# A token-mixing and expert kernel on one core: repeating weight loads, an earlier statistics instruction, and a shorter normalisation chain

## The chip, the core and the metric

The kernel runs on one core of a Trainium2 chip. The metric is the device time of one launch in microseconds (us), as the median of several runs. The profile is one further execution of the same program, taken by the hardware profiler.

## What is computed

The input x has 512 x 512 rows of 128 channels in float32. The reference, cut to what matters here:

```python
x = x + conv(_ln_c(x))          # _ln_c: (v - mean) / sqrt(var + 1e-6) over the 128 channels
t = x.reshape(512, 512, 128)
t = t + ffn(_ln_t(t))           # _ln_t: the same with 1e-5

# conv
a = sigmoid((x @ Wa1 + ba1) * (x @ Wa2 + ba2))      # 16 channels
b = sigmoid((x @ Wb1 + bb1) * (x @ Wb2 + bb2))
g = sigmoid(x @ Wg + bg)
z = einsum('bikc,bkjc->bijc', a, b)
return g * (_ln(z, ln2_g, ln2_b) @ Wz + bz)

# ffn: logits over 64 experts, a softmax over the tokens, the 8 best tokens of each expert
logits = x @ gate_w.T + gate_b
vals, idx = top_k(softmax(logits, axis=tokens), 8)
```

The rest of the ffn (two expert products of the 8 pooled tokens, and a scatter-add) is the kernel's tail and is not touched.

## The kernel before

It is written engine by engine: each engine has its own list of instructions, and semaphores order them across engines. Nothing reorders a list, so a wait holds everything behind it on its engine.

**Head.** SyncE's queue (SP) and ScalarE's queue load weights. The expanded Wz (`wz_raw`) and the two columns of the second normalisation (`ln2_col`) have to stand 8 times over the 128 partitions, 16 partitions each; a loop of `GT` = 8 on ScalarE's queue issues three transfers a turn (lines 642 to 645). SP issues 14 further weight transfers (lines 392 to 401) and, behind them, the input tiles (line 410). VectorE and TensorE wait for all of them (`weights_in`, lines 775 and 1295) and then prepare the weights.

**First stage** (`body1` on each engine). The work unit is a group of 8 tiles of 128 x 128. There are 256 groups, in chunks of 16 that form the body of a hardware loop; two groups with a common chain form a pair, 128 in all. For each group VectorE makes the statistics of the 8 tiles (`bn_stats`, line 868). In every even group it also runs the chain of the pair before (`norm_op`, lines 826 to 841): operations 0 to 12 on 128 x 16 numbers, one between two statistics, that lead from the statistics to the root of the inverse variance (`norm1[:, par, 0]`). Operation 3 (line 835) makes the mean. Operation 12 is line 813. Operation 13 (line 841) makes minus the mean times the root (`norm1[:, par, 1]`) and stands at the start of the next, odd group. It signals `norm_ready`. GpSimd waits for that and normalises 7 tiles of each group in place, as x times root plus the second column (line 524); VectorE does the eighth tile (line 912). TensorE transposes the tiles (line 1324), ScalarE moves them out of PSUM (line 673), TensorE projects them (line 1327), ScalarE makes gates and products (lines 664, 668, 681), and VectorE multiplies the two projections (line 863). In 4 of every 16 groups, all of them even, VectorE also copies turned `a` out of PSUM (line 924), behind operation 12.

**Second stage** (`body2`). Again 256 groups, 8 to a loop body. VectorE multiplies the gate with the projected z in two halves (line 1015, which signals `gated_low`, and line 1023). GpSimd adds x to each half (line 590, which signals `y_low`, and line 592). Four groups later come the logits of a group: VectorE takes the 8 largest of each row (`V.max`, line 1031) and their places (`V.max_index`, line 1035, two instructions in the trace: a load of the values and the search). The search waits for the maximum (`max_done`), and ScalarE's exponential (line 745) waits for the search. In odd groups VectorE then scales 8 tiles of logits (line 1044). Behind that it makes the statistics of the group's 8 tiles (line 1050); the first waits for `y_low`, the fifth for `y_ready`. In even groups the operations of a second chain (`root2_op`) stand between the statistics; its third operation is line 822. GpSimd has two more pieces of work in every 4 groups: sums over z (lines 548 and 551) and the normalised z (lines 568 and 572).

Of the kernel before, what the change touches and what calls it, by code (L numbers as in the profile page):

```python
# [9 lines left out]
ALU = mybir.AluOpType  # L10
# [4 lines left out]
CZ = 128  # L15
C = 16
# [15 lines left out]
GT = 8  # L32
# [9 lines left out]
CH1 = 13  # L42
# [10 lines left out]
def build(nc, x, Wa1, ba1, Wa2, ba2, Wb1, bb1, Wb2, bb2, ln2_g, ln2_b, Wg, bg, Wz, bz,  # L53
# [32 lines left out]
    with ctx:  # L86
# [300 lines left out]
        WEIGHT_DMAS = 5 + 4 + 1 + 2 + 1 + 1 + 3 * GT  # L387
# [109 lines left out]
        def _(pool):  # L497
# [17 lines left out]
            def body1(r):  # L515
                for u in range(U1):
# [6 lines left out]
                    for t in range(GT - 1):  # L523
                        norm = G.tensor_scalar(x_in[:, s, t], x_in[:, s, t], norm1[:, par, 0, i + t:i + t + 1],  # L524
                                               norm1[:, par, 1, i + t:i + t + 1], ALU.mult, ALU.add)
                        if t == HT - 1:
                            norm.then_inc(xn_low, 1)
# [111 lines left out]
        def _(act):  # L639
            A = nc.scalar  # L640

            for j in range(GT):
                act.dma_start(wz_raw[j * C:(j + 1) * C, :], Wz).then_inc(weights_in, 16)
                act.dma_start(ln2_col[j * C:(j + 1) * C, 0:1], ln2_g.unsqueeze(1)).then_inc(weights_in, 16)
                act.dma_start(ln2_col[j * C:(j + 1) * C, 1:2], ln2_b.unsqueeze(1)).then_inc(weights_in, 16)
# [126 lines left out]
        def _(dve):  # L772
# [53 lines left out]
            def norm_op(i, par, base):  # L826
# [7 lines left out]
                elif i == 3:  # L834
                    V.scalar_tensor_tensor(mean, tmp1[:, 0], 0.5, st[:, :, 4], ALU.mult, ALU.add).then_inc(chain1, 1)
                elif i == 4:
                    spread_op(3, st, tmp1, EPS_C, 2).then_inc(chain1, 1)
                elif i < 13:
                    root_op(i - 5, tmp1[:, 1], y, tmp1[:, 3], tmp1[:, 2]).then_inc(chain1, 1)
                else:  # L840
                    V.scalar_tensor_tensor(mean, mean, -1.0, y, ALU.mult, ALU.mult).then_inc(norm_ready, 1)  # L841

            def body1(r):
                for u in range(U1):
# [33 lines left out]
                    else:  # L878
                        chain(13)
# [30 lines left out]
                    if valid(m):  # L910
                        dve.wait_ge(norm_ready, (r * (U1 // 2) + v // 2) + 1)
                        V.tensor_scalar(x_in[:, v % NX1, GT - 1], x_in[:, v % NX1, GT - 1],
                                        norm1[:, v // 2 % 2, 0, v % 2 * GT + GT - 1:v % 2 * GT + GT],
                                        norm1[:, v // 2 % 2, 1, v % 2 * GT + GT - 1:v % 2 * GT + GT],
                                        ALU.mult, ALU.add).then_inc(xn_own, 1)
# [68 lines left out]
            def body2(r, h, rr):  # L984
                for u in range(U2):
# [40 lines left out]
                    if valid(m):  # L1026
# [4 lines left out]
                        V.max(out=cand[:, b, s, 0:K], in_=psum[:, 6, :]).then_inc(max_done, 1)  # L1031
                    if valid(m):
# [13 lines left out]
                    bn = valid(n)  # L1046

                    def stats(t):
# [465 lines left out]
```

## Time and profile before

| what | value |
|---|---|
| time, median of 3 runs | 2855.85 us (2851.41 to 2858.16) |
| the profiled execution's own time | 2850.01 us |
| its span from the first to the last instruction | 2848.3 us |
| granted TensorE clock, mean of the span | 0.963 |
| busy: TensorE, VectorE, ScalarE, GpSimd | 2449.9, 2471.4, 1572.0, 1836.3 us |
| the 16 DMA engines | 268 GB/s on the mean |

The busy time of an engine counts its instructions and not the semaphore waits between them. A duration of a VectorE instruction covers its passage through the engine's pipe, so two instructions that do not wait for each other overlap in the trace; the distance from one start to the next is what a slot costs. In the timeline, the last field in brackets is idle time of the engine ahead of the row and what ended it. A row marked with xN merges N instructions that follow one another.

### The profile page before, as it was taken

To read this page: it belongs to the slowest core of one execution; us is meant where nothing else is said; L and a number is where in the kernel's file an instruction comes from. 1 tells how busy PE (TensorE), PEld (TensorE's weight loads), DVE (VectorE), ACT (ScalarE), POOL (GpSimd) and SP (SyncE) were. 2 spreads that over 40 slices of the span, in tenths; PEclk is the share of its full clock that TensorE was granted. 3 is DMA by queue.
4 is the path that set the end of the run, shared out by engine and by line. 5 is a ranking of instruction groups with operands and counts; after the bars stand their busy time and mean duration, and the time that the engine had idled before them with its cause. 6 is when DMAs were issued, how large, how long until landed. Compare 5 with 4: busy or idle time off the path is not lost. (4 is left out here: it accounts for less than half of the span.)

```text
span 2848.3 us, 74950 instructions
## 1 busy us (share of the span) xinstructions
PE 2449.9 (86%) x16595; PEld 2031.7 (71%) x16595; DVE 2471.4 (87%) x9763; ACT 1572.0 (55%) x4032; POOL 1836.3 (64%) x2714
## 2 busy tenths in 40 slices
PE   5999999999999995898998888889998989988816
PEld 4888888888888883677776676667776767766614
DVE  6999999999999981799999889899998999999941
ACT  3877777777777771354554444455544445545410
POOL 4888888888888782565666555566655656655530
PEclk9999999999999998999999999999999999999957
DMA  5988888888888874788887787778888888889916
GB/s 168 278 283 269 285 279 276 277 270 265 281 278 274 273 251 131 245 295 275 292 289 272 268 276 271 274 268 287 292 271 274 283 269 290 288 301 369 361 34 241
DMA packets 276377, 763.53 MB, mean 268 GB/s; under 512 B 45594, under 2 KB 78812, under 8 KB 275932
## 3 DMA queue, kind: packets, MB, share of 16 engines
q1 hardware_dynamic: 246988, 740.20, 77.2%
q10 hardware_dynamic: 28560, 19.35, 2.3%
q8 instruction: 104, 1.70, 0.2%
q14 instruction: 213, 1.74, 0.2%
q0 software_dynamic: 512, 0.53, 0.1%
HBM read 472.00 MB, written 287.97 MB: 267 GB/s over the span
## 5 line engine op out<-in xcount | busy, mean ns | idle before, releaser
L524 POOL TENSOR_SCALAR arena<-arena 128x128 f32<-128x128 f32 x1792 | 858.3, 493 | 203.1 <-DVE arena L841 203.1
L1327 PE MATMUL psum<-w_all,arena 128*128 128x192 f32 x4096 | 911.3, 328 | 0.1
L590 POOL TENSOR_TENSOR arena<-arena 128x512 f32<-128x512 f32 x256 | 326.3, 1275 | 569.4 <-DVE arena L1015 376.5
L1327 PEld LDWEIGHTS psum<-w_all,arena 128*128 128x128 f32 x4096 | 631.3, 194 | 39.5 <-ACT arena L673 0.4
L1324 PE MATMUL psum<-ident,arena 128*128 128x128 f32 x2048 | 570.0, 279 | 80.2 <-POOL arena L524 47.9
L736 ACT ACTIVATE arena<-psum 128x1024 f32<-128x1024 f32 x256 | 267.1, 1043 | 475.7 <-PE psum L1408 466.2
L1050 DVE BATCH_NORM_STATS2 arena<-arena 128x6 f32<-128x128 f32 x2048 | 502.7, 281 | 7.4 <-POOL arena L590 5.0
L868 DVE BATCH_NORM_STATS2 arena<-arena 128x6 f32<-128x128 f32 x2048 | 506.3, 279 | 0.4 <-issue 0.3
L1408 PE MATMUL psum<-w_exp,arena 128*128 128x64 f32 x4096 | 489.7, 273 | 0.0
L1408 PEld LDWEIGHTS psum<-w_exp,arena 128*128 128x128 f32 x4096 | 482.3, 193 | 0.0
L1369 PE MATMUL psum<-arena 64*128 64x512 f32 x1024 | 299.3, 662 | 142.8 <-DVE arena L1023 140.7
L664 ACT ACTIVATE arena<-psum 128x512 f32<-128x512 f32 x512 | 306.6, 599 | 159.4 <-PE psum L1327 143.8
L1324 PEld LDWEIGHTS psum<-ident,arena 128*128 128x128 f32 x2048 | 288.5, 141 | 134.4 <-POOL arena L524 74.9
L1393 PEld LDWEIGHTS psum<-ident,arena 128*128 128x128 f32 x2048 | 238.5, 145 | 131.6 <-POOL arena L590 39.1
L592 POOL TENSOR_TENSOR arena<-arena 128x512 f32<-128x512 f32 x256 | 324.4, 1267 | 0.0
L1393 PE MATMUL psum<-ident,arena 128*128 128x128 f32 x2048 | 296.5, 284 | 31.7 <-ACT arena L736 16.0
L673 ACT ACTIVATE arena<-psum 128x512 f32<-128x512 f32 x512 | 309.2, 604 | 10.2 <-PE psum L1324 10.2
L1356 PEld LDWEIGHTS psum<-b_flat,arena 128*128 128x128 f32 x1024 | 194.1, 200 | 147.9 <-issue 109.3
L1356 PE MATMUL psum<-b_flat,arena 128*128 (+1 forms) x1024 | 269.1, 409 | 32.5 <-DMA arena<-aT_dram 28.3
L729 ACT ACTIVATE arena<-psum,arena 128x64 f32<-128x64 f32 x1024 | 223.0, 328 | 65.9 <-PE psum L1400 21.9
L745 ACT ACTIVATE psum<-psum,arena 128x512 f32<-128x512 f32 x256 | 169.5, 662 | 131.0 <-DVE arena L1035 121.5
L668 ACT ACTIVATE arena<-psum 128x256 f32<-128x256 f32 x512 | 197.4, 386 | 79.6 <-DVE arena L863 69.3
(187 smaller groups left out, 3250.7 us busy)
## 6 DMA issues: line engine op xcount, KB each, us to landing
arena<-in_x_dram SPq DMA_DIRECT2D x512, 512.0 KB, 5.2
gate_dram<-arena SPq DMA_DIRECT2D x256, 512.0 KB, 5.7
arena<-gate_dram SPq DMA_DIRECT2D x256, 512.0 KB, 5.8
out_dram<-arena SPq DMA_DIRECT2D x256, 512.0 KB, 3.3
arena<-aT_dram SPq DMA_DIRECT2D x128, 256.0 KB, 5.5
aT_dram<-arena SPq DMA_DIRECT2D x64, 256.0 KB, 2.5
b_flat<-in_L_ffn_weight_dram ACTq DMA_DIRECT2D x64, 256.0 KB, 6.3
b_flat<-in_L_ffn_weight_dram SPq DMA_DIRECT2D x32, 512.0 KB, 11.4
```

Of the source, the lines that this page charges most:

```text
L524: norm = G.tensor_scalar(x_in[:, s, t], x_in[:, s, t], norm1[:, par, 0, i + t:i + t + 1], norm1[:, par, 1, i + t:i + t + 1], ALU.mult, ALU ...
L590: G.tensor_tensor(yg[:, s, 0:HT], yg[:, s, 0:HT], xg[:, s, 0:HT], ALU.add).then_inc(y_low, 1)
L592: G.tensor_tensor(yg[:, s, HT:GT], yg[:, s, HT:GT], xg[:, s, HT:GT], ALU.add).then_inc(y_ready, 1)
L664: A.activation(g_out[:, v % 4, half * HT:(half + 1) * HT].rearrange("p (b t) c -> p b t c", b=2), banks[:, :, :, 4 * C:], ACT.Sigmoid).the ...
L673: A.activation(xT1[:, half], psum[:, half, :], ACT.Copy, bias=1.0).then_inc(xt_ready, 1)
L868: last = V.bn_stats(st1[:, u // 2 % 2, u % 2 * GT + t], x_in[:, u % NX1, t])
L1050: last = V.bn_stats(st2[:, u // 2 % 2, u % 2 * GT + t], yg[:, u % NX, t])
L1324: xt = PE.transpose(psum[:, half, t * P:(t + 1) * P], x_in[:, u % NX1, half * HT + t], ident[:, :])
L1327: pr = PE.matmul(psum[:, 2 + 2 * half + t // 2, at:at + 4 * C + CZ], xT1[:, half, t * P:(t + 1) * P], w_all[:, :], start=True, stop=True)
L1356: last = PE.matmul(psum[:, bank, 0:SLAB], at_in[:, slot, k], ba_all[:, k, c, z_cols(slab)], start=(k == 0), stop=(k == KB - 1))
L1393: last = PE.transpose(psum[:, 2 + t // HT, t % HT * P:(t % HT + 1) * P], yg[:, v % NX, t], ident[:, :])
L1408: last = PE.matmul(psum[:, 4 + v % 2, t * E:(t + 1) * E], yT[:, t * P:(t + 1) * P], w_exp[:, :], start=True, stop=True)
```

## The change

It does three things.

1. The 24 loads on ScalarE's queue become 3, each with a source that repeats over the 8 blocks of 16 partitions.
2. In the first stage operation 3 makes minus the mean, and the tiles are normalised as (x + minus the mean) times root. Operation 13 is gone: the chain has 13 operations, and operation 12 signals `norm_ready`.
3. In the second stage the first statistics of a group, with its wait for `y_low`, stands between the maximum and the search for its places, instead of behind the search and the scaled logits.

```diff
-CH1 = 13
+CH1 = 12
...
-        WEIGHT_DMAS = 5 + 4 + 1 + 2 + 1 + 1 + 3 * GT
+        WEIGHT_DMAS = 5 + 4 + 1 + 2 + 1 + 1 + 3
...
-                        norm = G.tensor_scalar(x_in[:, s, t], x_in[:, s, t], norm1[:, par, 0, i + t:i + t + 1],
-                                               norm1[:, par, 1, i + t:i + t + 1], ALU.mult, ALU.add)
+                        norm = G.tensor_scalar(x_in[:, s, t], x_in[:, s, t], norm1[:, par, 1, i + t:i + t + 1],
+                                               norm1[:, par, 0, i + t:i + t + 1], ALU.add, ALU.mult)
...
-            for j in range(GT):
-                act.dma_start(wz_raw[j * C:(j + 1) * C, :], Wz).then_inc(weights_in, 16)
-                act.dma_start(ln2_col[j * C:(j + 1) * C, 0:1], ln2_g.unsqueeze(1)).then_inc(weights_in, 16)
-                act.dma_start(ln2_col[j * C:(j + 1) * C, 1:2], ln2_b.unsqueeze(1)).then_inc(weights_in, 16)
+            act.dma_start(wz_raw, Wz.unsqueeze(0).to_broadcast([GT, C, CZ])).then_inc(weights_in, 16)
+            act.dma_start(ln2_col[:, 0:1], ln2_g.unsqueeze(1).unsqueeze(0).to_broadcast([GT, C, 1])).then_inc(weights_in, 16)
+            act.dma_start(ln2_col[:, 1:2], ln2_b.unsqueeze(1).unsqueeze(0).to_broadcast([GT, C, 1])).then_inc(weights_in, 16)
...
                 elif i == 3:
-                    V.scalar_tensor_tensor(mean, tmp1[:, 0], 0.5, st[:, :, 4], ALU.mult, ALU.add).then_inc(chain1, 1)
+                    V.scalar_tensor_tensor(mean, tmp1[:, 0], -0.5, st[:, :, 4], ALU.mult, ALU.subtract).then_inc(chain1, 1)
                 elif i == 4:
                     spread_op(3, st, tmp1, EPS_C, 2).then_inc(chain1, 1)
-                elif i < 13:
-                    root_op(i - 5, tmp1[:, 1], y, tmp1[:, 3], tmp1[:, 2]).then_inc(chain1, 1)
                 else:
-                    V.scalar_tensor_tensor(mean, mean, -1.0, y, ALU.mult, ALU.mult).then_inc(norm_ready, 1)
+                    root_op(i - 5, tmp1[:, 1], y, tmp1[:, 3], tmp1[:, 2]).then_inc(chain1 if i < 12 else norm_ready, 1)
...
                         chain(0, 1)
-                    else:
-                        chain(13)
...
                         V.max(out=cand[:, b, s, 0:K], in_=psum[:, 6, :]).then_inc(max_done, 1)
+                    bn = valid(n)
+
+                    def stats(t):
...
+                    if bn:
+                        dve.wait_ge(y_low, n + 1)
+                    stats(0)
                     if valid(m):
                         dve.wait_ge(max_done, m + 1)
...
-                    if bn:
-                        dve.wait_ge(y_low, n + 1)
                     if u == 2:
                         finish(0)
                     if u == 3:
                         finish(6)
-                    stats(0)
                     chain(2)
```

The tile that VectorE normalises itself (line 912) changes in the same way as GpSimd's.

On VectorE, at the boundary from an even to an odd group of the first stage, without the copy of line 924. Before:

```order
L912 TENSOR_SCALAR arena<-arena 128x128 [waits norm_ready]
L813 SCALAR_TENSOR_TENSOR arena<-arena 128x16 [waits chain1]
L841 SCALAR_TENSOR_TENSOR arena<-arena 128x16 [waits chain1]
L868 BN_STATS arena<-arena 128x6 [waits x_loaded5]
L868 BN_STATS arena<-arena 128x6 x7
```

And now, where the lines after the chain have lower numbers (line 813 is 812, 868 is 865, 912 is 907):

```order
L907 TENSOR_SCALAR arena<-arena 128x128 [waits norm_ready]
L812 SCALAR_TENSOR_TENSOR arena<-arena 128x16 [waits chain1]
L865 BN_STATS arena<-arena 128x6 [waits x_loaded5]
L865 BN_STATS arena<-arena 128x6 x7
```

The operation that waited for line 813 is gone, and the statistics follow line 813 directly.

On VectorE, an odd group of the second stage. Before:

```order
L1015 TENSOR_TENSOR arena<-psum,arena 128x512 [waits h_psum,g_loaded1]
L813 SCALAR_TENSOR_TENSOR arena<-arena 128x16 [waits chain2]
L1023 TENSOR_TENSOR arena<-psum,arena 128x512
L1031 MAX arena<-psum 128x8 [waits lt_psum]
L1035 MAX_INDEX arena<-arena,psum 128x8 [waits max_done]
L1044 TENSOR_TENSOR arena<-psum,arena 128x512 [waits l_psum,lt_psum,chain2]
L1050 BN_STATS arena<-arena 128x6 [waits y_low]
L1050 BN_STATS arena<-arena 128x6 x3
L1050 BN_STATS arena<-arena 128x6 [waits y_ready]
```

And now (the statistics are line 1031 of the changed kernel, the maximum 1026, the search 1041, the scaled logits 1050):

```order
L1010 TENSOR_TENSOR arena<-psum,arena 128x512 [waits h_psum,g_loaded1]
L812 SCALAR_TENSOR_TENSOR arena<-arena 128x16 [waits chain2]
L1018 TENSOR_TENSOR arena<-psum,arena 128x512
L1026 MAX arena<-psum 128x8 [waits lt_psum]
L1031 BN_STATS arena<-arena 128x6 [waits y_low]
L1041 MAX_INDEX arena<-arena,psum 128x8 [waits max_done]
L1050 TENSOR_TENSOR arena<-psum,arena 128x512 [waits l_psum,lt_psum,chain2]
L1031 BN_STATS arena<-arena 128x6 x3
L1031 BN_STATS arena<-arena 128x6 [waits y_ready]
```

The wait for GpSimd's add has moved ahead of the search and of the scaled logits.

## Rows read from the trace of the kernel before

**Rows 1.** Busy us (instructions) of PE, PEld, DVE, ACT, POOL in the two stages.
```profile
25.00:1060.00 1035.00, 956.29 (x6323) 861.26 (x6324) 965.61 (x4409) 782.85 (x1770) 854.17 (x1784) 1.00 0.84 270
...
1200.00:2715.00 1515.00, 1343.41 (x9048) 1059.88 (x9046) 1411.90 (x5047) 746.49 (x2157) 896.42 (x825) 0.97 0.84 288
```
**Rows 2.** Timeline of the head (start us, us): ScalarE's queue, SP's queue, VectorE.
```profile
0.83 0.42 ACTq L643 DMA_DIRECT2D arena<-in_L_conv_Wz_dram  x1
...
12.30 0.54 ACTq L645 DMA_DIRECT2D arena<-in_L_conv_ln_b_dram  x1
...
6.57 0.43 SPq L401 DMA_DIRECT2D arena<-in_L_conv_bz_dram  x1
7.12 0.84 SPq L410 DMA_DIRECT2D arena<-in_x_dram  x2
...
18.62 0.29 DVE L777 TENSOR_SCALAR arena<-arena 128x128 f32<-128x128 f32 x1 [18.62 <-DMA arena<-in_L_conv_ln_b_dram]
```
**Rows 3.** DMA issues: count, KB each, median us from issue to landing.
```profile
arena<-in_x_dram SPq DMA_DIRECT2D x512, 512.0 KB, 5.2
...
arena<-arena SPq DMA_DIRECT2D x1, 4.5 KB, 1.7
```
**Rows 4.** Timeline of the first stage, VectorE, a pair boundary without the copy.
```profile
611.15 0.17 DVE L813 SCALAR_TENSOR_TENSOR arena<-arena 128x16 f32<-128x16 f32 x1
611.47 0.17 DVE L841 SCALAR_TENSOR_TENSOR arena<-arena 128x16 f32<-128x16 f32 x1
611.56 0.86 DVE L868 BATCH_NORM_STATS2 arena<-arena 128x6 f32<-128x128 f32 x4
```
**Rows 5.** The same, a pair boundary with the copy.
```profile
591.88 0.16 DVE L813 SCALAR_TENSOR_TENSOR arena<-arena 128x16 f32<-128x16 f32 x1
592.16 0.69 DVE L924 COPY arena<-psum 128x512 f32<-128x512 f32 x1
592.77 0.17 DVE L841 SCALAR_TENSOR_TENSOR arena<-arena 128x16 f32<-128x16 f32 x1
592.85 0.48 DVE L868 BATCH_NORM_STATS2 arena<-arena 128x6 f32<-128x128 f32 x2
```
**Rows 6.** GpSimd's 14 tiles behind rows 4; TensorE's waits, 100 to 1060 us.
```profile
611.85 6.71 POOL L524 TENSOR_SCALAR arena<-arena 128x128 f32<-128x128 f32 x14 [1.21 <-DVE arena L841]
...
PE psum L1324 <- POOL arena L524: 35.2, 66, 0.9
```
**Rows 7.** Timeline, VectorE: chain operations beside GpSimd's tiles and behind their end.
```profile
617.44 0.28 DVE L806 TENSOR_TENSOR arena<-arena 128x16 f32<-128x16 f32 x1
...
617.87 0.28 DVE L808 SCALAR_TENSOR_TENSOR arena<-arena 128x16 f32<-128x16 f32 x1
...
618.66 0.18 DVE L810 SCALAR_TENSOR_TENSOR arena<-arena 128x16 f32<-128x16 f32 x1 [0.30 <-issue]
...
618.98 0.18 DVE L812 SCALAR_TENSOR_TENSOR arena<-arena 128x16 f32<-128x16 f32 x1
```
**Rows 8.** Timeline of the second stage, an odd group: VectorE, then GpSimd's first add.
```profile
1773.51 0.69 DVE L1031 MAX8 arena<-psum 128x8 f32<-128x512 f32 x1
1774.35 0.09 DVE L1035 MATCH_VALUE_LOAD arena<-arena,psum 128x8 f32 x1
...
1775.62 1.64 DVE L1050 BATCH_NORM_STATS2 arena<-arena 128x6 f32<-128x128 f32 x8
...
1773.09 1.27 POOL L590 TENSOR_TENSOR arena<-arena 128x512 f32<-128x512 f32 x1 [4.29 <-DVE arena L1015]
```
**Rows 9.** The even group behind it: VectorE, then GpSimd's two adds.
```profile
1779.47 0.09 DVE L1035 MATCH_VALUE_LOAD arena<-arena,psum 128x8 f32 x1
...
1780.35 0.86 DVE L822 SCALAR_TENSOR_TENSOR arena<-arena 128x16 f32<-128x16 f32 x1
...
1778.68 1.26 POOL L590 TENSOR_TENSOR arena<-arena 128x512 f32<-128x512 f32 x1
1779.90 1.27 POOL L592 TENSOR_TENSOR arena<-arena 128x512 f32<-128x512 f32 x1
```

More of the change, by code:

```diff
@@ L912, in body1 @@
                         V.tensor_scalar(x_in[:, v % NX1, GT - 1], x_in[:, v % NX1, GT - 1],
+                                        norm1[:, v // 2 % 2, 1, v % 2 * GT + GT - 1:v % 2 * GT + GT],
                                         norm1[:, v // 2 % 2, 0, v % 2 * GT + GT - 1:v % 2 * GT + GT],
-                                        norm1[:, v // 2 % 2, 1, v % 2 * GT + GT - 1:v % 2 * GT + GT],
-                                        ALU.mult, ALU.add).then_inc(xn_own, 1)
+                                        ALU.add, ALU.mult).then_inc(xn_own, 1)
                     if even:
@@ L1031, in body2 @@
                         V.max(out=cand[:, b, s, 0:K], in_=psum[:, 6, :]).then_inc(max_done, 1)
+                    bn = valid(n)
+                    def stats(t):
+                        if bn:
+                            last = V.bn_stats(st2[:, u // 2 % 2, u % 2 * GT + t], yg[:, u % NX, t])
+                            if t == GT - 1:
+                                last.then_inc(ybn_done, 1)
+                    if bn:
+                        dve.wait_ge(y_low, n + 1)
+                    stats(0)
                     if valid(m):
@@ L1045, in body2 @@
                                         root.unsqueeze(2).to_broadcast([P, GT, E]), ALU.mult).then_inc(logit_ready, 1)
-                    bn = valid(n)
-                    def stats(t):
-                        if bn:
-                            last = V.bn_stats(st2[:, u // 2 % 2, u % 2 * GT + t], yg[:, u % NX, t])
-                            if t == GT - 1:
-                                last.then_inc(ybn_done, 1)
-                    if bn:
-                        dve.wait_ge(y_low, n + 1)
                     if u == 2:
```

## The prediction

> **What bounds the kernel now.** I read the busy time by stretch first [rows 1]. The reader is to see two long stages that look alike: in the first stage (25 to 1060 us) VectorE is busy 965.6 of 1035 us and TensorE 956.3, with GpSimd at 854.2; in the second (1200 to 2715 us) VectorE is busy 1411.9 of 1515 us and TensorE 1343.4. VectorE is the fullest engine in both, and its list of instructions is fixed, so a slot that goes there is worth its length unless another engine takes the place. The timeline of the head comes next, then one pair boundary of the first stage, then one odd and one even group of the second, each on VectorE and on GpSimd side by side.
>
> **The head.** Today VectorE's first instruction starts at 18.62 us, released by a small transfer of the ScalarE queue [rows 2]. That queue issues 24 small transfers from 0.83 us on, the last at 12.30 us. The change leaves three. No row shows a transfer that repeats its source over 128 partitions. The nearest are today's own, 0.42 to 0.54 us an issue, and SP's input tiles, which also fill 128 partitions and take 0.84 us for two [rows 2]; even at twice that, three are issued by 0.83 + 3 x 0.9 = 3.5 us. At the other end they take what all 24 take now. Then the last of the setup's transfers is SP's own, issued at 6.57 us [rows 2]. It is small; a small transfer of that queue lands in 1.7 us, a 512 KB one in 5.2 us [rows 3]. So VectorE starts between 8.3 and 11.8 us; I take 9.1, since 0.5 KB is near the small row. Everything behind it moves together: the first input tile is issued right behind SP's last and is there before the statistics start, some 7 us later. **Gain 9.5 us**, bounds 6.8 to 10.3; if the repeating form is as slow as all 24, nothing, and a loss only if it were slower than that, which no row suggests.
>
> **First stage, one instruction fewer per pair.** There are 128 pairs of groups. The chain of 14 small operations on VectorE loses its last one (line 841), which today waits for the one before it (line 813). What the pair loses depends on what lies between the two, and there are two forms.
> In 64 pairs nothing lies between [rows 4]: line 813 starts at 611.15, line 841 at 611.47, the next statistics at 611.56. A statistics instruction that needs nothing of the chain follows 0.09 us behind; a dependent one follows 0.32 us behind. Without line 841 the statistics move up by 0.32 us: 64 x 0.32 = 20.5 us.
> In the other 64 a copy out of PSUM (line 924) fills the wait [rows 5]: only the slot from 592.77 to 592.85 goes, 64 x 0.08 = 5.1 us. But there GpSimd is released by line 813 instead of by line 841, 592.77 - 591.88 = 0.89 us earlier relative to VectorE's work. GpSimd starts 0.38 us behind its release and works 6.71 us on 14 tiles [rows 4, 6]. While it works, until 611.85 + 6.71 = 618.56, a chain operation plus a statistics instruction takes 0.43 us (617.44 to 617.87); once it has stopped, 0.32 (618.66 to 618.98) [rows 7]. Starting 0.89 us earlier it ends two such steps earlier: 2 x 0.11 = 0.22 us, 64 x 0.22 = 14.1 us.
> Together 39.7 us, 0.31 of the 8.09 us that a pair takes (1035 us over 128). What could be late next: GpSimd needs 6.71 us of a pair that becomes 7.78, so it still waits for VectorE. TensorE has 1035 - 956.3 = 78.7 us of idle time [rows 1], of which 35.2 us are waits for GpSimd, whose tiles now come earlier with VectorE [rows 6]. That covers 39.7 us on the whole, but not in every stretch, so I give back 4. **Gain 35.7 us**, bounds 11.5 (only the slot of 0.09 us, 128 times) and 45 (0.35 per pair, if GpSimd's earlier end helps the other 64 a little too). The multiply-add of each tile on GpSimd, 1792 times, and on VectorE, 256 times, becomes an add-multiply with the same operands and sizes. I take no cost; no row has that order of operations, so the price may be anything from a small gain to a loss, and the last rival is about it. The earlier operation of line 835 only changes sign and costs the same.
>
> **Second stage, a statistics instruction between maximum and index.** Of 256 groups, each now has its first statistics ahead of the index search. The aim is visible in an odd group [rows 8]: the maximum starts at 1773.51, is 0.69 us long, and the index's first part starts only at 1774.35, a hole of 0.15 us. A statistics instruction takes a slot of 0.19 us (eight of them span 1.64, the last 0.28 long). If its data were there, it would be free. But its data is GpSimd's first half-tile add (line 590), and that ends at 1773.09 + 1.27 = 1774.36. The wait for it now stands ahead of the index search, the scaled logits (line 1044) and all that VectorE has behind them. The index then starts at 1774.36 + about 0.03 + 0.19 = 1774.58 instead of 1774.35, and the second statistics 1.27 us behind that, at 1775.85; today it starts at 1775.62 + 0.19 = 1775.81. So an odd group loses 0.04 us: 128 x 0.04 = **+5 us**.
> In every other even group the add is later still, because GpSimd has sums of z in front of it [rows 9]: the add ends at 1778.68 + 1.26 = 1779.94, the index would start at 1780.17 instead of 1779.47, and the chain operation behind it (line 822) would come up at 1780.35 - 0.19 + 0.70 = 1780.86. That looks like a loss of 0.5 us in 64 groups. But today line 822 takes 0.86 us where its like take 0.18 beside an idle GpSimd [rows 7], and it ends at 1781.21, as GpSimd's second add ends (1779.90 + 1.27 = 1781.17): it is held until GpSimd is through. It would be held to that same end at 1780.86 too. So I take these groups at nothing, covered by line 822's hold; without that cover they cost 0.5 x 64 = 32 us. In the remaining even groups no sums of z stand in front, the add is nearly on time, and line 822 comes up while the second add runs, so again nothing. The index is also later for ScalarE's exponential, by 0.2 to 0.7 us, and the transposes of the next logits stand behind that; but nearly a whole group lies before the next maximum, so I count nothing for it. **Second stage: +5 us**, bounds -5 and +37.
>
> **Sum.** -9.5 - 35.7 + 5 = -40.2 us. The profiled execution took 2850.0 us and would take 2809.8. It stands 5.8 us below the median of the runs, 2855.85; taken from the median, the forecast is **2815.6 us**. A measurement of this kernel can tell about 0.2% from no change, 5.7 us.
>
> **The rivals.**
> 1. *The wait costs nothing of its own.* If VectorE could not have started the statistics earlier in any case, because an instruction starts only when the one ahead is through its pipe, then line 841 is worth its slot alone: 128 x 0.09 = 11.5 us. Sum -9.5 - 11.5 + 5 = -16, **2840 us**. Against it: 0.32 us behind a producer and 0.09 us behind one that is not, in the same three rows [rows 4]. By the Trainium skill, "VectorE: DVE Perf Modes", section on the DRAIN that cannot be avoided, a semaphore between two VectorE operations costs nothing extra, because the next one waits for the pipe to empty anyway. The trace here does not agree: instructions of 0.17 us start 0.09 us apart. Chance 0.07.
> 2. *The hoisted wait is not absorbed.* Line 822 is held for some other reason than GpSimd's add, so the late add costs VectorE its 0.5 us in 64 even groups: +32 on top, -40.2 + 32 = -8, **2848 us**. For it: the add is plainly late there. Against it: the end of line 822 meets the end of GpSimd's add within 0.04 us. Chance 0.07.
> 3. *The head does not get shorter.* The repeating transfers take as long as the 24 did, or SP's last lands late: -30.7, **2825 us**. Chance 0.05. This is the way in which the change would not do what it says.
> 4. *GpSimd becomes the bound (slower).* If its add-multiply takes longer than its multiply-add by x per tile, its 14 tiles take 6.71 + 14x. From x = 0.10 us on, that is more than today's 8.09 us of a pair, and the stage is slower than before. With x = 0.15 us a pair takes 8.81: (8.81 - 8.09) x 128 = 92 us, less 4.5 of the other parts, **2943 us**. For it only that no row shows the new order; against it, that the number of operands and of elements is the same. Chance 0.03.
>
> **How the numbers follow.** Forecast 0.78, rivals 0.07, 0.07, 0.05, 0.03. The forecast's own range: best case -10.3 - 45 - 5 = -60 would be 2796, all of it at once is unlikely, so 2800; worst with 6.8 in the head and half-way between 11.5 and 35.7 in the first stage, -6.8 - 23.6 + 5 = -25, 2830. The stated range reaches up to the first rival, **2800 to 2840**; the second and the fourth lie outside. Faster by over 0.2%: forecast, rivals 1, 2 and 3, less the mixtures of them that cancel: 0.91. Within 0.2%: 0.05, rivals 1 and 2 together or a mild form of 4. Slower: 0.04.
>
> **What would show it.** Right: VectorE's first instruction near 9 us; no instruction between line 813's successor and the statistics, which start 0.09 us behind it; pairs shorter by about 0.3 us in either form; GpSimd's tiles still at 0.48 us; in the second stage an idle of about 0.2 to 0.3 us ahead of the first statistics in odd groups, put down to GpSimd's add, and the held chain operation shorter in the even groups where the add is late, with the same group length. Wrong: tiles of over 0.55 us on GpSimd, pairs shorter by no more than 0.1 us, or a second stage longer by 20 us or more.

## The result, and the profile after

The changed kernel takes 2846.37 us, the kernel before 2855.53 us beside it on the same chip: ratio 0.997, interval 0.996 to 0.9979. It is faster by 0.3%, where 1.4% was forecast, and lies outside the range of 2800 to 2840. The profiled execution after took 2839.65 us (before 2850.01). By VectorE's first and last instructions of each part, in us (the 7.0 us of weight preparation behind VectorE's first instruction are the same in both and left out):

```
part                                  before   after   forecast   measured
up to VectorE's first instruction       18.6     8.6      -9.5      -10.0
first stage, first to last statistics 1025.8  1013.5     -35.7      -12.3
between the stages                     103.6   102.6       0         -1.0
second stage, groups 0 to 191         1180.5  1170.4  }            -10.1
second stage, slab 6 (192 to 223)      193.0   206.8  } +5         +13.8
second stage, slab 7 (224 to 255)      180.5   186.9  }             +6.4
the rest                               139.3   142.2       0         +2.9
```

The busy time of the same two stretches as in [rows 1], 10 us earlier, in the same columns:

```profile
15.00:1050.00 1035.00, 963.00 (x6384) 866.80 (x6384) 961.54 (x4286) 782.62 (x1793) 853.03 (x1792) 1.00 0.85 274
1190.00:2705.00 1515.00, 1363.82 (x8950) 1067.79 (x8949) 1377.08 (x4996) 738.46 (x2130) 884.55 (x814) 0.95 0.82 284
```

GpSimd still needs 853 us for its 1792 tiles: the new order of addition and multiplication costs nothing. The head, in the timeline of ScalarE's queue and VectorE, against [rows 2]:

```profile
0.84 1.25 ACTq L642 DMA_DIRECT2D arena<-in_L_conv_Wz_dram  x1
2.11 0.61 ACTq L643 DMA_DIRECT2D arena<-in_L_conv_ln_g_dram  x1
2.75 0.60 ACTq L644 DMA_DIRECT2D arena<-in_L_conv_ln_b_dram  x1
...
8.58 0.29 DVE L776 TENSOR_SCALAR arena<-arena 128x128 f32<-128x128 f32 x1 [8.58 <-DMA arena<-in_L_conv_bz_dram]
```

Three issues of 0.6 to 1.25 us, and VectorE is now released by SP's own last transfer, as the forecast had it. The two forms of a pair boundary, VectorE's timeline, against [rows 4, 5]:

```profile
209.57 0.17 DVE L812 SCALAR_TENSOR_TENSOR arena<-arena 128x16 f32<-128x16 f32 x1
209.65 0.86 DVE L865 BATCH_NORM_STATS2 arena<-arena 128x6 f32<-128x128 f32 x4
...
239.91 0.17 DVE L812 SCALAR_TENSOR_TENSOR arena<-arena 128x16 f32<-128x16 f32 x1
240.22 0.69 DVE L919 COPY arena<-psum 128x512 f32<-128x512 f32 x1
240.83 0.86 DVE L865 BATCH_NORM_STATS2 arena<-arena 128x6 f32<-128x128 f32 x4
```

Without the copy the statistics stand 0.08 us behind the chain's last operation, where line 841 took another 0.32; with it, right behind the copy. Both as forecast. So the missing 23 us lie elsewhere in the pair. One pair's front, first after, then before (VectorE's timeline; the chain's operations in order c0 to c4 are lines 817, 819, 821, 834, 822 after and 818, 820, 822, 835, 823 before):

```profile
234.49 0.40 DVE L817 TENSOR_TENSOR arena<-arena 128x16 f32<-128x16 f32 x1
234.81 0.17 DVE L819 SCALAR_TENSOR_TENSOR arena<-arena 128x16 f32<-128x16 f32 x1
...
235.13 0.20 DVE L821 SCALAR_TENSOR_TENSOR arena<-arena 128x16 f32<-128x16 f32 x1
235.49 0.30 DVE L834 SCALAR_TENSOR_TENSOR arena<-arena 128x16 f32<-128x16 f32 x1
235.70 0.28 DVE L865 BATCH_NORM_STATS2 arena<-arena 128x6 f32<-128x128 f32 x1
236.28 0.34 DVE L822 SCALAR_TENSOR_TENSOR arena<-arena 128x16 f32<-128x16 f32 x1 [0.29 <-issue]
```
```profile
246.71 0.19 DVE L818 TENSOR_TENSOR arena<-arena 128x16 f32<-128x16 f32 x1
246.82 0.17 DVE L820 SCALAR_TENSOR_TENSOR arena<-arena 128x16 f32<-128x16 f32 x1
...
247.15 0.20 DVE L822 SCALAR_TENSOR_TENSOR arena<-arena 128x16 f32<-128x16 f32 x1
247.49 0.19 DVE L835 SCALAR_TENSOR_TENSOR arena<-arena 128x16 f32<-128x16 f32 x1
247.59 0.29 DVE L868 BATCH_NORM_STATS2 arena<-arena 128x6 f32<-128x128 f32 x1
247.82 0.22 DVE L823 SCALAR_TENSOR_TENSOR arena<-arena 128x16 f32<-128x16 f32 x1
```

From c0 to c4 it is 236.28 - 234.49 = 1.79 us after and 1.11 before: c0 and c3 last 0.40 and 0.30 us instead of 0.19, and what stands behind them comes late. This is one pair with a large loss. For the mean I add up the distance from each VectorE start to the next, slot by slot, over the 8 pairs of a pass and over ten passes (3 to 12), in us per pass of 16 groups; there are 16 passes' worth of pairs. The kernels e4 to e18 are those of the next section.

```
slots              before after |  e4   |  e17   e18 |  e7    e6   e12  |  e9   e10
c0 to c3             5.58  7.57 |  6.93 |  5.25  6.10|  5.49  7.40  6.17|  5.52  5.53
c4                   1.19  1.34 |  1.53 |  0.82  0.83|  1.21  1.54  1.31|  0.93  0.95
c5 to c8             7.03  6.59 |  7.07 |  4.60  5.06|  4.84  4.77  4.87|  4.44  4.64
c9 to c11            4.30  3.11 |  3.98 |  2.30  2.23|  4.41  3.73  4.29|  2.48  2.29
c12 and c13          3.15  1.54 |  0.67 |  3.18  1.54|  3.34  1.03  0.85|  2.64  0.97
statistics          27.46 27.66 | 27.58 | 28.42 29.74| 27.83 28.13 28.09| 28.65 30.12
products             7.40  7.48 |  7.42 |  7.50  7.51|  7.27  7.72  7.54|  7.68  7.75
own tile, even group 2.36  2.05 |  2.11 |  3.18  2.05|  2.11  2.05  2.07|  2.09  2.05
own tile, odd group  4.13  4.38 |  4.24 |  4.80  4.95|  2.88  2.10  2.52|  2.06  2.04
copy                 2.43  2.43 |  2.43 |  2.43  2.43|  2.41  2.43  2.40|  2.43  2.43
a pass              65.04 64.17 | 63.97 | 62.48 62.44| 61.79 60.89 60.11| 58.92 58.77
```

After against before: the last operations save 1.61 us a pass, c5 to c11 1.63, and c0 to c4 take 2.14 back.

The trace shows what holds them. Of the 400 operations c0 to c4 of these ten passes 30 last over 0.24 us before and 211 after; 28 of the 30 and 198 of the 211 end within 0.05 us behind the end of one of GpSimd's tiles, which start 0.43 us apart. Together the 400 last 1.78 us a pass longer after, most of the 2.14. Of the 560 operations c5 to c11 474 are held so before and 334 after. With the shorter chain the holds have moved from its end to its front.

In the second stage a regular odd group shows what was forecast, against [rows 8] (VectorE, timeline):

```profile
1659.43 0.69 DVE L1026 MAX8 arena<-psum 128x8 f32<-128x512 f32 x1
1660.30 0.29 DVE L1031 BATCH_NORM_STATS2 arena<-arena 128x6 f32<-128x128 f32 x1 [0.18 <-POOL arena L590]
1660.52 0.07 DVE L1041 MATCH_VALUE_LOAD arena<-arena,psum 128x8 f32 x1
```

Statistics wait for GpSimd's add, the index begins 1.09 us behind the maximum instead of 0.84, and the median odd group takes 4.99 us instead of 4.95. In a late even group line 821 (822 before) lasts 0.35 us in place of 0.86 [rows 9], and the median even group is 0.01 to 0.05 us shorter. That hold was rarer than the prediction had it: line 822 lasted over 0.5 us in 46 of its 128 times in this stage before, not in 64, and in 1 after.

The +20 us of slabs 6 and 7 (a slab is 32 groups; in slabs 1 to 7 the first 24 of them run as three passes of a hardware loop) are something else. In slabs 1, 4 and 6 VectorE stands still a little behind the backward branch of the slab's loop, for no reason that the trace names. Slab 6, VectorE's timeline, then the same place of slab 2 in the kernel before:

```profile
2405.71 0.69 DVE L1010 TENSOR_TENSOR arena<-psum,arena 128x512 f32<-128x512 f32 x1 [1.55 <-issue]
2406.32 0.18 DVE L817 TENSOR_TENSOR arena<-arena 128x16 f32<-128x16 f32 x1
2410.52 0.18 DVE L819 SCALAR_TENSOR_TENSOR arena<-arena 128x16 f32<-128x16 f32 x1 [4.03 <-issue]
```
```profile
1587.90 0.69 DVE L1015 TENSOR_TENSOR arena<-psum,arena 128x512 f32<-128x512 f32 x1 [1.58 <-issue]
...
1593.20 0.09 DVE L1035 MATCH_VALUE_LOAD arena<-arena,psum 128x8 f32 x1 [3.21 <-issue]
```

The kernel before has such stalls in slabs 2, 3 and 5: eight groups with a branch behind them take 49.6 to 52.6 us there, and 47.4 to 47.7 in its slabs 1, 4 and 6. Slab 7 of the changed kernel has none. Its +6.4 us stand beside waits of VectorE for TensorE (2350 to 2700 us: us, times, longest), where the kernel before waits 0.3 us in the same part; what delays TensorE there is not shown:

```profile
DVE arena L1026 <- PE psum L1395: 4.6, 5, 2.1
DVE arena L1010 <- PE psum L1364: 2.6, 2, 1.8
```

### The profile page after: what moved, and what is told of

Its sections match the earlier page's. It is cut to its first block and busy times, and to the rows that moved or that the text cites. A ratio compares the mean times of both kernels' runs of the same rounds, so it can differ in the third digit from the quotient of the medians.

```text
span 2837.9 us, 74554 instructions
## 1 busy us (share of the span) xinstructions
PE 2480.1 (87%) x16595; PEld 2046.8 (72%) x16595; DVE 2443.5 (86%) x9635; ACT 1562.8 (55%) x4032; POOL 1831.1 (65%) x2714
## 5 line engine op out<-in xcount | busy, mean ns | idle before, releaser
L1031 DVE BATCH_NORM_STATS2 arena<-arena 128x6 f32<-128x128 f32 x2048 | 518.2, 283 | 66.1 <-POOL arena L590 63.0
L865 DVE BATCH_NORM_STATS2 arena<-arena 128x6 f32<-128x128 f32 x2048 | 506.5, 278 | 1.9 <-issue 0.3
L1403 PE MATMUL psum<-w_exp,arena 128*128 128x64 f32 x4096 | 496.9, 276 | 0.0
L1403 PEld LDWEIGHTS psum<-w_exp,arena 128*128 128x128 f32 x4096 | 490.4, 196 | 0.0
L1364 PE MATMUL psum<-arena 64*128 64x512 f32 x1024 | 305.3, 674 | 113.6 <-DVE arena L1018 110.7
L1351 PE MATMUL psum<-b_flat,arena 128*128 (+1 forms) x1024 | 264.6, 404 | 31.4 <-DMA arena<-aT_dram 25.6
## 6 DMA issues: line engine op xcount, KB each, us to landing
b_flat<-in_L_ffn_weight_dram SPq DMA_DIRECT2D x32, 512.0 KB, 11.5
```

The costliest lines, as they stand in the source:

```text
L865: last = V.bn_stats(st1[:, u // 2 % 2, u % 2 * GT + t], x_in[:, u % NX1, t])
L1031: last = V.bn_stats(st2[:, u // 2 % 2, u % 2 * GT + t], yg[:, u % NX, t])
L1351: last = PE.matmul(psum[:, bank, 0:SLAB], at_in[:, slot, k], ba_all[:, k, c, z_cols(slab)], start=(k == 0), stop=(k == KB - 1))
L1403: last = PE.matmul(psum[:, 4 + v % 2, t * E:(t + 1) * E], yT[:, t * P:(t + 1) * P], w_exp[:, :], start=True, stop=True)
```

## Experiments

Theory A: VectorE's chain operations with two inputs wait for GpSimd's running tile, and the shorter chain moves them into a worse phase. Theory B: another engine holds the pair. Theory C, formed on the second result: the place of a loop in VectorE's instruction stream decides where it stalls. Times are medians; ratios are against the kernel before on the same chip.

**One part alone.** e1_head has only the three transfers, e2_chain only the shorter chain, e3_hoist only the earlier statistics.

> The three repeating loads alone. VectorE's first instruction moves from 18.62 us to 8.6 us as in the changed kernel, and nothing behind it changes: 10 us faster than the kernel before (ratio 0.9965). If the two stages gave part of it back, under 7 us.

> The shorter chain alone. The changed kernel's first stage is 12 us shorter, where 36 were forecast. Theory A (GpSimd's tiles meet the first four operations of the next chain at another moment, and the shared SBUF interface makes VectorE wait there): the removed slot and wait give 25 us, the meeting takes 11 to 13 back, so 12 us faster (0.996), with the first four operations of the chain 2.0 us longer per 8 pairs. Theory B (TensorE and ScalarE become the bound): also some 12 us, but with VectorE's product (line 863) waiting for ScalarE and the chain's own slots unchanged.

> The earlier statistics alone. The median lengths of the groups in the second stage of the changed kernel are 0.04 us longer in odd groups and 0.04 us shorter in even ones: no change (ratio 0.999 to 1.001). If the waits ahead of the search cost what the naive sum says in the late even groups, 32 us slower (1.011).

e1: 2851.58 us, 0.9966 (0.9953 to 0.9979), as expected. e2: 2857.87, 0.9986 (0.9975 to 0.9997), 4 us where 12 were expected: its first stage took 1014.7 us, 11 less, and its slots are those of the changed kernel within 0.1 us a pass, but slab 6 took 209.2. e3: 2876.21, 1.004 (1.0023 to 1.0056), slower: slab 7 took 198.4 us instead of 180.5, with two stalls of 6.29 and 5.53 us behind its loop's branch; all else is as before. The parts alone add up to -0.08%, the whole change is -0.30%. The intervals are too wide to tell these two apart, but the traces do not add either: each part moves the stalls of the loops differently.

**The chain's last operation behind the copy.**
```
-                    if even:
-                        chain(12)
                     rm, w = chunk_of(r, u, 5), (u - 5) % U1
...
+                    if even:
+                        chain(12)
```

> The changed kernel with operation 12 behind the copy out of PSUM instead of ahead of it, in the 64 pairs that have the copy: GpSimd is released where line 841 stood before, so its tiles meet the next chain as they did in the kernel before. Theory A: the first four operations behind a copy pair go back to their old slots, 1.3 us per 8 pairs, but the last operations meet GpSimd's tiles again, 1.2 us per 8 pairs: within 5 us of the changed kernel, with the loss moved from the front of the chain to its end. Theory B: the first stage as long as in the changed kernel, and the chain's slots as there.

2839.47 us, 0.9915 (0.9897 to 0.9933), better than the changed kernel. By the slots c0 to c3 fall by 0.64 us a pass and c5 to c11 rise by 1.35, the held operations of c0 to c4 fall from 211 to 127 and those of c5 to c11 rise from 334 to 447: the loss goes from the front to the end, as theory A had it. The gain in time was not expected; the first stage is 4.0 us shorter, and the profiled run, 2848.0 us, is at the top of this kernel's runs and does not show the rest.

**No backward branch on VectorE.** e5 to e8 write VectorE's hardware loops out; the other engines keep theirs.
```
-                with eng.Fori(at, at + GS // U2 - 1) as r:
-                    body(r, h, None)
+                if flat:
+                    for r in range(at, at + GS // U2 - 1):
+                        body(r, h, None)
```

> The changed kernel with VectorE's seven hardware loops of the second stage (one per slab, three passes each) written out, so that VectorE takes no backward branch there; all else is as changed. Theory C (VectorE stands still for 2.3 to 6.9 us just behind the backward branch in some slabs, in slabs 1, 4 and 6 of the changed kernel and in 2, 3 and 5 of the kernel before, because of where the loop lies in its instruction stream): all three passes of each of slabs 1 to 6 take 47.5 us each, none 50 to 54; groups 0 to 191 take 1158 us instead of 1170.4, slab 6 takes 193 instead of 206.8; the run 2846 - 25 = 2821 us. Rival (the stalls come from a transfer or another engine that is late at these places, and the branch only stands beside them): the stalls stay, 2846 us, within 4 us.

> The kernel before this one with VectorE's loop of the first stage written out too (14 passes). In the changed kernel the first chain operation behind each backward branch waits 0.93 to 1.64 us. Theory C: that wait falls to what GpSimd's running tile costs (0.1 to 0.5 us), stage 1 goes from 1013.5 to about 1000 us, the run to 2808 us. Rival (that wait is GpSimd's tile, which is what the trace names in 8 of 13 passes): stage 1 stays at 1013 us, the run at 2821 us.

> The kernel before with VectorE's loops of both stages written out, nothing else changed. Beside e6_flat_both it gives what the change is worth where no backward branch stands in the way. Theory C: stage 1 1025.8 - 13 = 1013 us, second stage -22 us (three stalled slabs), the run 2855.5 - 35 = 2820 us, so the change is worth 12 us: 10 of the head, some 13 of the first stage, less what the earlier statistics give back. If the forecast's own sum were right but for the branches, it would be 40 us.

> VectorE's loops of both stages written out, the short head, the short chain, the last chain operation behind the copy of the transposed scores (as in e4_copy_first), and the statistics of the second stage where the kernel before had them. Theory A and C together: first stage as e6_flat_both less 4 us, no waits of VectorE for GpSimd at each slab's start (8 x 1.15 us) and none for the first statistics: 2808 - 4 - 8 = 2796 us. Rival (the earlier statistics help once the branches are gone): not under e6_flat_both.

e5: 2800.16, 0.98 (0.9773 to 0.9827). e6: 2743.61, 0.9602 (0.9577 to 0.9626). e7: 2758.26, 0.9641 (0.9617 to 0.9665). e8: 2729.82, 0.956 (0.9535 to 0.9585), the best of all, 4.4% under the kernel before. Theory C named the direction but only half of the size for e5 (25 of 46 us) and some third for e6 and e7 (35 to 40 us of over 100). In e6 groups 0 to 191 take 1134.8 us (1170.4 with loops), slab 6 188.4 (206.8), the first stage 969.3 (1013.5). Eight groups of a slab that never stalled take 46.0 us instead of 47.5, so the branch's stalls are one part. The other is what a loop gives VectorE's own sequencer beside them: the trace of the kernel before records 3652 register instructions and 35 branches there, that of e7 none. No run tells the two apart. In the first stage, e7 against before: the own tile of the odd group loses 1.25 us a pass, all in the pair that holds the branch, and c5 to c8 lose 2.19 us a pass in every pair. And without loops the change is worth 2758.26 - 2743.61 = 14.7 us, the first stage 981.0 - 969.3 = 11.7: as little as with them. So the loops explain the stalls of the second stage, not why the shorter chain gave so little.

**The loops moved.** In e11_moved 48 semaphore increments stand between the stages.
```
             phase1(dve, body1)
+            for _ in range(48):
+                dve.sem_inc(dve_gate, 1)
```

> The changed kernel with hardware loops as it has them, and 48 semaphore increments put into VectorE's instructions between the two stages, where VectorE waits some 100 us anyhow. They only move the code of the second stage's loops by 48 places. Theory C: the stalls move. In the five kernels with loops, a slab stalled where its loop of 315 (297) instructions lay across four pieces of some 124.5 instructions, and not where it lay across three. By that count slabs 2, 5 and 7 stall here, and 1, 4 and 6 no longer: slab 6 (groups 192 to 223) falls from 206.8 to 193 us, slab 7 rises from 187 to 200 us, groups 0 to 191 stay within 5 us of 1170. Rival (the stalls are bound to the groups or to the transfers): slabs 1, 4 and 6 stall as before.

2845.58 us, 0.9975 (0.9964 to 0.9987). The stalls went where the count put them: eight groups that hold a branch take 50.0 and 51.7 us in slab 2, 49.6 and 51.0 in slab 5, 51.4 and 53.9 in slab 7, and 47.4 to 47.7 in slabs 1, 4 and 6. Slab 3 has one of 50.5, which was not expected, but that is no stall at a branch: VectorE waits 2.11 us for TensorE there, six groups ahead of the branch. Slab 6 took 193.5, slab 7 200.3, groups 0 to 191 1173.4 us. What is fetched shows it as well. The DMA queues of the changed kernel, first 200 us around slab 1, which stalls, then 115 us of slab 2, which does not (a row of queue 14 would stand between these two); last, 110 us of slab 2 of the kernel before, which does (queue, packets, MB, share):

```profile
q14 instruction: 19, 0.16, 0.2%
q8 instruction: 5, 0.08, 0.2%
```
```profile
q10 hardware_dynamic: 1320, 0.16, 0.9%
q8 instruction: 1, 0.02, 0.1%
```
```profile
q14 instruction: 12, 0.10, 0.3%
```

Where a loop does not stall, queue 14 brings no instructions at all for 115 us; where it does, it brings them in every pass. In all 21 loops of the second stage of the kernel before, the changed one and e11, the second and third pass bring 4 to 6 packets each where the slab stalls and none where it does not. Written out (e6), the same groups bring one or two packets and do not stall, so it is the fetch behind a branch that costs. By the Trainium skill, "Runtime: NRT & Kernel Launch", section on instruction fetch mechanics, a taken branch whose target lies outside the engine's present window of two pages must wait for that page. The trace agrees on the wait: 4.03 us in the rows above, and none in the slabs whose loops bring nothing in. On how much stays, the traces decide. With VectorE's recorded instructions, its sequencer's included, counted off in pieces of 128 (this length and where the count starts are fitted), the 35 loops of the five different layouts (before, changed, e2, e3, e11) sort without a miss: the 16 that lie over four pieces stall, the 19 over three do not. (The expectation counts fewer instructions to a loop, 315 for 323, and so pieces of 124.5.) The profile does not say whose queue 14 is; its packets over the whole run fall from 211 to 164 when only VectorE's loops are written out (e6).

**GpSimd taken away.** e9 and e10 are e7 and e6 with GpSimd's tiles cut to 32 of 128 columns, so that the other 96 are left as loaded; e17 and e18 are before and changed, loops kept, with the same cut.
```
-                        norm = G.tensor_scalar(x_in[:, s, t], x_in[:, s, t], norm1
+                        norm = G.tensor_scalar(x_in[:, s, t, 0:32], x_in[:, s, t, 0:32], norm1
```

> e7_before_flat (the kernel before with VectorE's loops written out) with GpSimd's 14 normalised tiles per pair of the first stage cut to 32 of their 128 columns; the other 96 columns stay as they were loaded, so this part of the normalisation is left out. It takes most of GpSimd's time away from beside VectorE's chain. Theory A (VectorE's operations with two inputs wait for GpSimd's running tile): c2, c6 and c10 to c12, 0.19 to 0.45 us a slot in e7, fall to 0.09 to 0.2, the pair from 7.7 to about 7.1 us, the stage from 981 to about 910 us. Rival B (TensorE or ScalarE sets the pair once VectorE is this short): the stage stays over 960 us.

> e6_flat_both (the changed kernel with VectorE's loops written out) with the same cut of GpSimd's tiles to 32 of 128 columns. Theory A: what the shorter chain saves is no longer given back in c0, c3 and c4, so that this kernel's first stage is 20 to 37 us shorter than that of e9_before_thin (c12 and c13 alone were 2.31 us a pass of 16 in the kernels with full tiles), against 11.7 us between e6 and e7. Rival B: the difference stays at 12 us or less, the products' and the matmuls' waits grow instead.

> The kernel before, hardware loops and all, with GpSimd's normalised tiles of the first stage cut to 32 of 128 columns (the rest of this normalisation is left out). Theory A: c5 and c10 to c12 lose some 0.1 us a slot, the pass of 16 groups goes from 65.0 to 62 or 63 us, the first stage from 1026 to about 985 us. Theory B: within 10 us of 1026.

> The changed kernel, hardware loops and all, with the same cut. Theory A: c0 to c3 stand as in e17_before_thin_loops (within 0.5 us a pass, where the full tiles make it 2.0), and the last two operations save 1.5 to 2 us a pass, so that its first stage is 24 to 32 us shorter than that of e17, twice the 12.3 us between the full kernels. Theory B: 12 us or less, c0 to c3 again 2 us a pass longer than in e17.

e9: 2721.95, 0.9537 (0.9524 to 0.9551), first stage 939.1 us. e10: 2710.5, 0.951 (0.9493 to 0.9527), 935.4. e17: 2817.34, 0.9865 (0.9845 to 0.9885), 985.2. e18: 2811.74, 0.9845 (0.9828 to 0.9862), 980.8. The cut was smaller than meant: a tile's mean went from 505 to 420 ns only. Even so no operation of the chain lasts over 0.24 us in e9 and e10, and one in e17, and e17's stage is 40.6 us shorter than before's, as theory A had it (e9's, 939.1, lies between the 910 of theory A and the 960 of its rival). But what they take away is c5 to c11 (11.33 to 6.90 us a pass), not c0 to c3 (5.58 to 5.25). And the change is worth 4.4 us there and 3.7 in e10, where 24 to 32 and 20 to 37 were expected: **theory A fell as the whole answer**. In e9 and e10 TensorE is the floor (100 to 900 us, columns of rows 1; e9 first):

```profile
100.00:900.00 800.00, 797.17 (x5427) 734.31 (x5426) 747.46 (x3742) 660.15 (x1520) 609.92 (x1521) 1.00 0.93 302
```
```profile
100.00:900.00 800.00, 797.65 (x5442) 735.82 (x5440) 738.28 (x3645) 661.48 (x1523) 609.00 (x1523) 1.00 0.93 304
```

TensorE is busy 99.7% of both, so 58.8 us is about the least that a pass can take here (an estimate, from that share). What the chain saves becomes a wait of VectorE's product (line 871 in e9, 868 in e10). As far as the profile names a releaser, it is ScalarE's sigmoid of the product before (line 689 in e9, 688 in e10); the larger part has none. The waits, same window (engine, line, releaser: us, times, longest):

```profile
DVE arena L871 <- issue: 10.0, 39, 0.6
DVE arena L871 <- ACT b_flat L689: 7.2, 31, 0.4
```
```profile
DVE arena L868 <- issue: 26.7, 55, 0.9
DVE arena L868 <- ACT b_flat L688: 8.9, 42, 0.5
```

17.2 us became 35.6. In e18, 3.6 us a pass above that floor, the 1.64 saved at the last operations and 1.13 at the own tile of the even group go in three ways: 0.85 into c0 to c3, 0.46 into c5 to c8, and 1.32 into the statistics' slots. The last two are the slots right ahead of the product, c6 in the even groups and a statistics instruction in the odd ones. So theory B holds once GpSimd is small; with whole tiles it is the chain's front. Where the 0.85 us come from stays open: only 11 of the 400 operations c0 to c4 last over 0.24 us there.

**Where the tiles lie, and what the sequencer costs.** e12_copy_first_flat is e6 with the edit of e4. e13, e14 and e15 are e6 with 2, 4 and 7 semaphore increments ahead of GpSimd's first tile of a pair; e16 is e6 with a second increment ahead of each chain operation on VectorE:
```
                     dve.wait_ge(chain1, base + i)
                     dve.sem_inc(dve_gate, 1)
+                    dve.sem_inc(dve_gate, 1)
```

> e6_flat_both with the last chain operation behind the copy of the transposed scores: e8_best with the earlier statistics put back. It tells which of the two gave e8 its 14 us over e6. Theory A: the copy's place gives nearly all (the first stage of e8 was 10.6 us shorter, its second stage equal), so 2730 to 2734 us. Rival (the earlier statistics cost): 2740 us or more.

> e6_flat_both with two semaphore increments more on GpSimd between its wait for the chain's end and its first tile of each pair, some 0.1 us. Theory A (phase): c0 (0.27 us a slot in e6) waits for the running tile and lengthens by about the delay, or jumps back to 0.12 once the tile falls past it; the stage moves by 3 to 12 us to either side, and not in proportion to the delay over e13, e14 and e15. Theory B (the pair is held elsewhere): c0 to c4 keep their slots, the stage stays at 969 us within 3 us while GpSimd's idle time of 0.5 us a pair takes the delay up.

> As e13_pool_2 with four increments, some 0.2 us. Theory A: another phase, so that the sum of c0 to c4 differs from that of e13_pool_2 by over 0.5 us per pass of 16 groups. Theory B: 969 us within 3 us.

> As e13_pool_2 with seven increments, some 0.4 us, close to the length of one tile (0.43 us between starts), so that theory A expects nearly the phase of e6 with c0 at 0.2 to 0.3 us, and the stage within 8 us of e6's 969. Theory B: GpSimd has almost no idle time left, the stage is at or above 969 us, growing with the delay.

> e6_flat_both with a second semaphore increment ahead of each chain operation from the third on, 11 more instructions a pair for VectorE's sequencer and none for its datapath. If the sequencer's work lies open in the chain (as the 0.20 us slots of c6 to c9 with register arithmetic against 0.09 without suggest), each costs about 0.05 us: 128 x 11 x 0.05 = 70 us at most, 30 us if half hides behind the statistics. If the slots were the datapath's (the forecast's reading), nothing: within 3 us of 2743.6.

e12: 2733.55, 0.9581 (0.9567 to 0.9595), first stage 957.5 us, 11.8 under e6 by one operation placed behind a copy: c0 to c4 give back 1.46 of the 2.24 us a pass that they take more in e6 than in e7. Whether the earlier statistics cost anything beside it (e8 has none, 0.956) is inside the intervals. e13: 2758.38, 0.9654 (0.9626 to 0.9682); e14: 2746.91, 0.9617 (0.9596 to 0.9638); e15: 2755.69, 0.965 (0.9628 to 0.9673); first stages 974.9, 972.4 and 979.8 us against 969.3. The time does not follow the delay, and e15 misses theory A's 8 us with 10.5. c0 to c4 make 8.47, 8.99 and 8.04 us a pass against 8.94, in the order of their held operations, 185, 235 and 145 against 225: the phase decides which slots pay, but none of the three phases was a better one. e16: 2790.24, 0.977 (0.9746 to 0.9793), first stage 1013.4: 44.1 us for 128 x 11 = 1408 increments, 0.031 us each. That is net: the statistics' slots, at whose end most of the increments stand, grow by 5.05 us a pass, and c0 to c11 fall by 3.3, since only 48 operations are still held by a tile, not 506. VectorE's sequencer lies open on the path.

## Why the prediction was wrong

- **The head** was right: -10.0 for -9.5, by the step forecast.
- **Line 841's slot and wait** was right: 25.6 us forecast, 1.61 x 16 = 25.8 measured in c12 and c13. Rival 1 (an instruction starts when the pipe ahead is empty anyway) would have given about the stage's total, 11.5 us for 12.3, but by a mechanism that these slots exclude. The 0.09 us that the prediction sets against it stand between instructions that do not need each other; dependent ones stand 0.32 us apart for a length of 0.17.
- **GpSimd ends earlier**: 14.1 us forecast, 1.63 x 16 = 26 measured in c5 to c11. The sign was right. The reason given for rows 7, a step of 0.43 us beside a tile and 0.32 behind, was a part of it: in e7, whole tiles but neither branches nor register arithmetic, c5 to c8 fall by 2.19 us a pass, so the sequencer stood in those slots too.
- **The step that failed** is "what could be late next ... I give back 4". It looked at GpSimd's and TensorE's idle time. The price lay on VectorE itself, in the first operations of the next pair's chain: 2.14 x 16 = 34 us, eight times the 4. So the stage gained 12.3 us where 35.7 were forecast, under 0.1 us a pair, which the prediction itself had named as a sign of being wrong. A pair is a ring: VectorE's chain releases GpSimd, whose tiles run into VectorE's next chain, while TensorE and ScalarE feed VectorE's product. The runs show that a shorter chain meets either the tiles (c0 to c4 in the changed kernel, e2, e6) or the product's wait (e10, e18). They show by e4 and e12 that another order gets part of it back. That the tiles hold these operations is shown by where the held ones end; why this order's phase meets so many of them and that of the kernel before so few was not shown, and the three delays found no rule.
- **The second stage's groups** were right: +0.04 us in odd groups, nothing lost in even ones, line 822's hold gone as the cover foreseen. Rival 2 fell with it; that the measured 2846 lies beside its 2848 is chance.
- **The stalls** had no term in the sum. The change makes VectorE's code ahead of these loops shorter, by an operation with its wait in every pair that is written out; the stalls move from slabs 2, 3, 5 to 1, 4, 6, and groups 0 to 191 win 10.1 us while slab 6 loses 13.8. The 6.4 us of slab 7, with its waits for TensorE, had no term either. "Issue" gaps stood in the trace before and were not read. Rivals 3 and 4 fell: the transfers did shorten the head, and GpSimd's tiles kept their length.

## What to carry to other kernels

Follow a saving on the fullest engine once round the ring, to the first instructions of the next pass on the same engine: what they cost depends on how they meet the other engines' work, and the saving has just moved them against it. Where an engine runs a hardware loop, look for gaps put down to "issue" behind its branch and for the instruction queue's packets before costing anything else; here they were worth 101 us, the change 9. After a small change in code length, compare kernels slab by slab, since a fetch stall that moves is as large as the change.

## What the runs showed that was not expected

- VectorE's loops cost 2859.28 - 2758.26 = 101 us (e7 against before, same chip): single gaps of 1.4 to 6.5 us behind a branch in three or four slabs, 1.25 us at each branch of the first stage, and register instructions that stand between chain operations.
- A semaphore increment that waits for nothing cost VectorE 0.031 us net (e16), though it freed most operations from their holds.
- An operation of VectorE's chain that runs long beside GpSimd ends with GpSimd's tile: all 474 of c5 to c11 that last over 0.24 us in the ten passes of the kernel before end within 0.05 us behind a tile's end.
- A GpSimd tile of 32 columns took 420 ns where one of 128 took 505.
